# Sums over features as two rounded passes, stage 0 split from its PSUM banks, and another tail

## The diff under test

The sum of squares of stages 0 and 1 is left in two float32r tiles, the rounded sum and its remainder (last tile of the operands that the stage has used up), and goes through two float32r passes with a matrix of ones in float32r, in place of one float32 product. In stage 0 ScalarE and VectorE read the banks themselves and `work` is not written; the banks are freed by the square and the low part. In the last batch the carried scale is an approximate reciprocal root of ScalarE from the bank and one Newton step on VectorE, the token scales of tiles 2 and 3 are made in the same way, and tile 3 is finished and stored ahead of tile 2. The very first fold step runs its three passes one after the other over the four banks.

```
         ones = sb("ones", [P, P])
+        ones_r = sb("ones_r", [P, P], F32R)
         trig_col = sb("trig_col", [P, 3, 2 * L * KT])
...
+        def sum_parts(b, st):
+
+            return feature_h[st][:, KT - 1, :], feature_l[st][:, KT - 1, :]
+
         def sums(b, st, m):
...
         def x_source(bb):
             return amp if bb < 2 else path_t
+
+        TILES = [(b, st, i) for b in range(B) for st in range(STAGES) for i in range(NT)]
+        y_at = {t: n + 1 for n, t in enumerate(TILES)}
+        v_at = {t: n + 1 for n, t in enumerate(t for t in TILES if t[1])}
+        OUT_LAST = (0, 1, 3, 2)
...
                     load_stack(b + 2)
-                for i in range(NT):
-                    sp.wait_ge(out_done, b * NT + i + 1 + NT)
+                for n, i in enumerate(range(NT) if with_next else OUT_LAST):
+                    sp.wait_ge(out_done, b * NT + n + 1)
                     sp.dma_start(out[b, :, i, :], res[:, i, :]).then_inc(stored[i], 16)
...
             nc.gpsimd.memset(q_stack[:, :].bitcast(F32), 0.0).then_inc(const_done, 1)
-            nc.gpsimd.memset(ones[:, :], 1.0).then_inc(const_done, 1)
+            own.inc(nc.gpsimd.memset(ones[:, :], 1.0), pool)
+            nc.gpsimd.tensor_tensor(ones_r[:, :], ones[:, :], ones[:, :], ALU.mult).then_inc(const_done, 1)
             own.inc(nc.gpsimd.memset(minus_half[:, :], -0.5), pool)
             own.inc(nc.gpsimd.memset(eps_sum[:, :], D * EPS), pool)
             own.inc(nc.gpsimd.memset(newton_a[:, :], -0.5 * math.sqrt(D)), pool)
             own.inc(nc.gpsimd.memset(newton_b[:, :], 1.5 * math.sqrt(D)), pool)
-
-            nc.gpsimd.memset(corr[:, :], 0.0).then_inc(out_done, NT)
-            nc.gpsimd.memset(root[:, :], 0.0).then_inc(v_done, NT)
...
                                             ALU.add).then_inc(res_done, 1)
-                carried_scale(b)
+                if with_next:
+                    carried_scale(b)
                 token_scale(b, 0)
...
+            def high_source(b, st, m):
+
+                if st == 0:
+                    act.wait_ge(y_mm, y_at[b, st, m])
+                    return bank[Y_BANK + m][:, :], bias_col[:, 0, m:m + 1]
+                act.wait_ge(v_done, v_at[b, st, m])
+                return work[:, m, :], 0.0
+
             def z_high(b, st, m):
-                act.wait_ge(v_done, b * 16 + st * KT + m + 1 + NT)
-                nc.scalar.activation(feature_h[st + 1][:, m, :], work[:, m, :], ACT.Copy).then_inc(zhi, 1)
+                source, column = high_source(b, st, m)
+                nc.scalar.activation(feature_h[st + 1][:, m, :], source, ACT.Identity,
+                                     bias=column).then_inc(zhi, 1)
...
                     act.wait_ge(sq_done, b * NT)
-                nc.scalar.activation(squares[n % 2], work[:, m, :], ACT.Square).then_inc(squared, 1)
+                source, column = high_source(b, st, m)
+                nc.scalar.activation(squares[n % 2], source, ACT.Square, bias=column).then_inc(squared, 1)
...
                 act.wait_ge(sq_done, b * NT + i + 1)
-                nc.scalar.activation(root[:, n:n + 1], sumsq[:, n:n + 1], ACT.Sqrt,
+                nc.scalar.activation(root[:, n:n + 1], sumsq[:, n:n + 1], ACT.Abs_reciprocal_sqrt,
                                      bias=eps_sum[:, 0:1]).then_inc(rooted, 1)
+
+            def carried_root(b):
+
+                act.wait_ge(norm_mm, b * 3 + 3)
+                nc.scalar.activation(root[:, 2 * NT:3 * NT], bank[NORM_BANK][:, 0:NT],
+                                     ACT.Abs_reciprocal_sqrt).then_inc(rooted, 1)
...
                 else:
+                    carried_root(b)
                     for i in range(NT):
...
             def feature_out(b, st, m):
                 n = st * KT + m
-                dve.wait_ge(y_mm, b * 16 + n + 1)
+                dve.wait_ge(y_mm, y_at[b, st, m])
                 column = bias_col[:, st, m:m + 1]
-                if st == 0:
-                    dve.wait_ge(out_done, b * NT + m + 1)
+                if st == 1:
+                    if b:
+                        dve.wait_ge(out_done, (b - 1) * NT + m + 1)
                     if b == 0 and m >= 2:
                         dve.wait_ge(stage_done, 3 * KT + m + 1)
-                    nc.vector.tensor_scalar(work[:, m, :], bank[Y_BANK + m][:, :], column, None,
-                                            ALU.add).then_inc(v_done, 1)
                 else:
                     dve.wait_ge(squared, b * 12 + n - KT + 1)
                     dve.wait_ge(zlo, b * 12 + n - KT + 1)
-                    dve.wait_ge(tau_done, b * 2 + st)
-                    nc.vector.scalar_tensor_tensor(work[:, m, :], tau, column, bank[Y_BANK + m][:, :],
-                                                   ALU.mult, ALU.add).then_inc(v_done, 1)
+                dve.wait_ge(tau_done, b * 2 + st)
+                nc.vector.scalar_tensor_tensor(work[:, m, :], tau, column, bank[Y_BANK + m][:, :],
+                                               ALU.mult, ALU.add).then_inc(v_done, 1)
...
                     dve.wait_ge(norm_mm, b * 3 + st)
-                    last = nc.vector.scalar_tensor_tensor(sum_sq, sum_sq, EPS, squares[n % 2], ALU.mult, ALU.add)
+                    sum_h, sum_l = sum_parts(b, st - 1)
+                    own.inc(nc.vector.scalar_tensor_tensor(sum_sq, sum_l.bitcast(F32), EPS, squares[n % 2], ALU.mult,
+                                                           ALU.add), dve)
+                    last = nc.vector.scalar_tensor_tensor(sum_sq, sum_h.bitcast(F32), EPS, sum_sq, ALU.mult, ALU.add)
+                elif m == KT - 1 and st < 2:
+                    sum_h, sum_l = sum_parts(b, st)
+                    dve.wait_ge(added, sums(b, st, m) - 1)
+                    own.inc(nc.vector.tensor_tensor(sum_h, sum_sq, squares[n % 2], ALU.add), dve)
+                    own.inc(nc.vector.tensor_tensor(sum_sq, sum_sq, sum_h.bitcast(F32), ALU.subtract), dve)
+                    last = nc.vector.tensor_tensor(sum_l, sum_sq, squares[n % 2], ALU.add)
                 else:
                     dve.wait_ge(added, sums(b, st, m) - 1)
                     last = nc.vector.tensor_tensor(sum_sq, sum_sq, squares[n % 2], ALU.add)
                 last.then_inc(added, 1)
             def z_low(b, st, m):
-                dve.wait_ge(zhi, b * 12 + st * KT + m + 1)
-                nc.vector.tensor_tensor(feature_l[st + 1][:, m, :], work[:, m, :],
-                                        feature_h[st + 1][:, m, :].bitcast(F32), ALU.subtract).then_inc(zlo, 1)
+                dve.wait_ge(squared if st == 0 else zhi, b * 12 + st * KT + m + 1)
+                high, low = feature_h[st + 1][:, m, :], feature_l[st + 1][:, m, :]
+                if st == 0:
+                    nc.vector.scalar_tensor_tensor(low, bank[Y_BANK + m][:, :], bias_col[:, 0, m:m + 1],
+                                                   high.bitcast(F32), ALU.add, ALU.subtract).then_inc(zlo, 1)
+                else:
+                    nc.vector.tensor_tensor(low, work[:, m, :], high.bitcast(F32), ALU.subtract).then_inc(zlo, 1)
...
+            def newton(c, value, eps):
+
+                own.inc(nc.vector.scalar_tensor_tensor(corr[:, c], value, eps, root[:, c], ALU.add, ALU.mult), dve)
+                own.inc(nc.vector.scalar_tensor_tensor(corr[:, c], corr[:, c], -0.5 * math.sqrt(D), root[:, c],
+                                                       ALU.mult, ALU.mult), dve)
+                own.inc(nc.vector.scalar_tensor_tensor(rstd[:, c], corr[:, c], 1.5 * math.sqrt(D), root[:, c],
+                                                       ALU.add, ALU.mult), dve)
+
+            def carried_last(b):
+
+                dve.wait_ge(rooted, 1)
+                newton(slice(2 * NT, 3 * NT), bank[NORM_BANK][:, 0:NT], 0.0)
+
             def carried_sum(b):
...
             def token_out(b, i):
                 n = 3 * NT + i
-                dve.wait_ge(y_mm, b * 16 + n + 1)
-                dve.wait_ge(rho_done, b + 1)
+                dve.wait_ge(y_mm, y_at[b, STAGES - 1, i])
+                if b < B - 1:
+                    dve.wait_ge(rho_done, b + 1)
                 dve.wait_ge(squared, b * 12 + 2 * KT + i + 1)
...
             def gain_last(b, i):
-                dve.wait_ge(v_done, b * 16 + (STAGES - 1) * NT + i + 1 + NT)
+                dve.wait_ge(v_done, v_at[b, STAGES - 1, i])
                 nc.vector.tensor_tensor(turn[i], work[:, i, :], gb[:, 0, :], ALU.mult).then_inc(gained, 1)
             def scale_last(b, i):
                 n = (STAGES - 1) * NT + i
-                c = slice(n, n + 1)
-                dve.wait_ge(sq_done, b * NT + i + 1)
-                own.inc(nc.vector.tensor_scalar(var[:, c], sumsq[:, c], D * EPS, None, ALU.add))
-                dve.wait_ge(rooted, i - 1)
-                own.inc(nc.vector.reciprocal(root[:, c], root[:, c]), dve)
```

(49 more changed lines are left out.)

## What the kernel has to compute

```
for each of 4 batches, x is 512 tokens x 512 features:
    c   = x @ W.T + scaling[a] * (x @ A[a].T) @ Bm[a].T         # a = the batch's adapter
    amp = sigmoid(c @ amp_w + amp_b);  ph = tanh(c @ ph_w + ph_b) * pi
    h   = (cos(ph) + sin(ph)) * amp
    for l in range(2):
        ent = (h @ ent_w[l] + ent_b[l]) @ ent_pw[l] + ent_pb[l]
        h = layer_norm(h + ent, ln3_g[l], ln3_b[l])
        t[p] = h @ path_w[l, p] + path_b[l, p]
        h = layer_norm(h + sum_p t[p] * (cos(phase[l, p]) + sin(phase[l, p])), ln4_g[l], ln4_b[l])
    out = x + h
layer_norm(x, g, b) = (x - mean) * rsqrt(mean((x - mean)^2) + 1e-5) * g + b
```

## The kernel as it stood

| | |
|---|---|
| time, median of 3 runs | 443.58 us (441.71 to 443.76) |
| profiled execution | 441.23 us, span 439.4 us |
| granted TensorE clock | 0.995 |
| PE / PEld busy | 421.5 us (96%) / 339.1 us (77%) |
| DVE / ACT / POOL busy | 288.0 us (66%) / 248.8 us (57%) / 74.1 us (17%) |
| chain that ended last | PE 80%, DVE 10%, ACT 4%, issue 4%, POOL 1% |

### Its profile

How to read it: one execution, slowest core, us unless ns; L and a number is a source line. 1 busy time by engine, 2 the same in 40 slices (tenths; PEclk the granted TensorE clock), 3 DMA queues, 4 the chain that set the end, 5 groups by cost and what they waited for, 6 DMA issues and landing times.

```text
span 439.4 us, 5259 instructions
## 1 busy us (share of the span) xinstructions
PE 421.5 (96%) x1864; PEld 339.1 (77%) x1864; DVE 288.0 (66%) x422; ACT 248.8 (57%) x405; POOL 74.1 (17%) x124
## 2 busy tenths in 40 slices
PE   8999999999999998999999999999999999997990
PEld 7888887888888875777887687888768788875770
DVE  4767986785398877635558471747837274768765
ACT  6726644775975676577634647745356583343333
POOL 3250000120120500000033310023240002404011
PEclk9999999999999999999999999999999999999997
DMA  8774764484173420000001600000220000140002
GB/s 262 259 286 122 239 227 156 159 284 138 62 223 129 180 77 21 1 0 0 13 13 58 231 0 1 0 24 21 76 95 2 0 1 0 48 145 0 1 1 95
DMA packets 12846, 40.12 MB, mean 91 GB/s; under 512 B 2322, under 2 KB 2322, under 8 KB 11796
## 3 DMA queue, kind: packets, MB, share of 16 engines
q1 hardware_dynamic: 12820, 39.78, 26.4%
HBM read 34.53 MB, written 5.24 MB: 91 GB/s over the span
## 4 chain that ended last, share of the span: by engine, by line
PE 80%; DVE 10%; ACT 4%; issue 4%; POOL 1%; DVEq 0%; POOLq 0%
PE bank L1306 29%; PE bank L1168 25%; PE bank L1238 17%; DVE work L974 2%; ACT z_h L693 2%; PE bank L1242 2%; PE bank L1325 2%; DVE x_l L885 2%; PE bank L1155 1%; DVE raw L1043 1%; PE bank L1177 1%; PE bank L1218 1%; PE bank L1328 1%; DVE work L980 1%; ACT work L543 1%
## 5 line engine op out<-in xcount | busy, mean ns | idle before, releaser
L1306 PE MATMUL bank<-h_h,stage_h 128*128 128x512 f32 x128 | 52.4, 410 | 2.2 <-DVE h_l L1002 2.1
L1306 PE MATMUL bank<-h_l,stage_h 128*128 128x512 f32 x128 | 50.5, 395 | 0.0
L1306 PE MATMUL bank<-h_h,stage_l 128*128 128x512 f32 x128 | 50.5, 395 | 0.0
L1238 PE MATMUL bank<-x_h,mb_h 128*128 128x512 f32 x128 | 50.4, 394 | 0.0
L1238 PE MATMUL bank<-x_l,mb_h 128*128 128x512 f32 x128 | 49.9, 390 | 0.0
L1238 PE MATMUL bank<-x_h,mb_l 128*128 128x512 f32 x128 | 49.9, 390 | 0.0
L693 ACT ACTIVATE z_h<-work 128x512 fp32r<-128x512 f32 x32 | 20.1, 629 | 44.2 <-DVE work L974 26.3
L1014 DVE TENSOR_TENSOR fold<-bank,fold 128x512 f32<-128x512 f32 x8 | 5.5, 692 | 43.5 <-ACT fold L712 43.5
L455 POOL TENSOR_TENSOR corr<-var,newton_a 128x2 f32<-128x2 f32 (+1 forms) x11 | 4.5, 412 | 168.1 <-DVE var L1021 167.5
L1002 DVE TENSOR_TENSOR z_l<-work,z_h 128x512 fp32r<-128x512 f32 x32 | 22.1, 692 | 15.2 <-ACT z_h L693 13.8
L1306 PEld LDWEIGHTS bank<-h_h,stage_h 128*128 128x128 f32 x128 | 24.0, 188 | 10.0 <-DVE h_l L1002 3.0
(11 more groups left out here) (188 smaller groups left out, 1053.0 us busy)
## 6 DMA issues: line engine op xcount, KB each, us to landing
raw<-in_ent SPq DMA_DIRECT2D x24, 512.0 KB, 4.5
work<-in_ent SPq DMA_DIRECT2D x8, 512.0 KB, 4.5
raw<-in_xr SPq DMA_DIRECT2D x4, 1024.0 KB, 4.8
out<-raw SPq DMA_DIRECT2D x16, 256.0 KB, 2.6
raw<-in_path SPq DMA_DIRECT2D x6, 512.0 KB, 4.1
fold<-in_ap SPq DMA_DIRECT2D x8, 256.0 KB, 5.7
amp<-in_xt SPq DMA_DIRECT2D x2, 1024.0 KB, 5.1
path_t<-in_xt SPq DMA_DIRECT2D x2, 1024.0 KB, 5.8
```

Of the source, the lines that this page charges most:

```text
L1238: nc.tensor.matmul(dst, a[:, k, c], v[:, k, :], start=k == 0 and n == 0, stop=False)
L1306: last = nc.tensor.matmul(dst, a, v, start=k == 0 and p == 0, stop=k == KT - 1 and p == 2)
```

## Expected

TensorE's passes and few waits bound batches 0 to 2; a chain of normalisation, VectorE tiles and next stage bounds batch 3's end. -2.3 - 0.8 + 1.6 - 2.1 = -3.6 us: 440.0 us, range 437.4 to 442.6.

## Timing with the edit

New time over old: 0.9885, so faster.

| | before | after |
|---|---|---|
| time, median | 443.67 us (441.71 to 444.2, 4 runs) | 438.22 us (437.73 to 438.69, 4 runs) |
| ratio, 95% interval | | 0.9885 (0.9852 to 0.9918) |
| profiled execution, span | 441.23 us, 439.4 us | 438.49 us, 436.7 us |
| granted TensorE clock | 0.995 | 0.989 |
| PE / DVE / ACT / POOL busy, us | 421.5 / 288.0 / 248.8 / 74.1 | 421.1 / 294.5 / 249.0 / 74.3 |

The kernel became 1.15% faster; the forecast was 440.0 us. The kernel before takes either about 441.5 or about 443.6 us (of 13 runs made beside the first four experiments, seven lay from 441.30 to 441.83 and six from 443.28 to 444.14), for a reason that stays open, and its profiled execution is one of the short ones.

What follows compares the result with a forecast made beforehand.

Steps and rivals of the forecast that it cites:

- Six sum products in batches 0 to 2 give 0.39 us each, -2.3: TensorE, batches 0 to 2: two passes (0.47 us) replace a float32 product (0.86), 0.39 less on each of six: -2.3.
- VectorE brings p_stack about 0.4 us earlier in two batches, -0.8: Batches 1, 2: three operations for one cost +1.4, but four reads into work fall away; p_stack 0.4 earlier, twice: -0.8.
- Batch 3 loses 1.6, through one more VectorE operation in two stages and the rounding ahead of the second sum product: Batch 3's chain: operation of 0.68 twice, rounding 1.4 less 0.39 and 0.3 slack, first product 0.4 earlier: about +1.6 us.
- The tail gives 2.1: Kernel end: carried scale without copy and GpSimd -1.6 us, two last scales shorter -0.5; -2.1 in the sum.
- The earlier first fold step gains nothing, since the warm-up holds TensorE: Kernel start: the earlier first fold step was to gain nothing, because the warm-up holds TensorE.
- Slower, about 446, if the roundings are not paid for by the reads that fall away: Rival: roundings ahead of p_stack unpaid, TensorE stands 1.4 us longer in two batches, batch 3 loses double; about 446; slower 0.08.

Runs made afterwards that it cites:

- the first four experiments: Changed kernel with float32 product back in all batches (438.32 us), in batch 3 alone (437.2), tail of before back (440.0), stage 0 through work (448.65).

## Looking back

### Why the prediction was right, and where it was right by luck

**The main cause is the split of stage 0 from its banks.** With the split alone (and the new first fold step) the kernel took 439.04 us beside 443.4 (ratio 0.9909, 0.9876 to 0.9942); the whole change took 438.22 beside 443.67 (0.9885). A tile of stage 0 cost VectorE 1.4 us in place of 2.05, and no wait of TensorE was left in batches 0 to 2, which went from 365.85 to 361.39 us. Before, TensorE had waited 3.4 us there for VectorE: 2.3 for p_stack, the operand of the next batch's adapter product, and 1.1 for batch 0's first sum of squares; the first pass after such a wait took 0.47 us where others take 0.23. The rest of the gain is the tail: with the tail of before put back the changed kernel took 440.0 us, 1.8 more, and its last stretch 17.67 us in place of 16.08. The two worths, 4.4 and 1.8, do not add up exactly to the 5.5 of the whole.

**The two passes are worth nothing here.** With the float32 product put back the changed kernel took 438.32 us, which its runs (435.79 to 438.96) do not tell from 438.22. By the traces the passes gain 0.41 us in batches 0 to 2 and lose 0.7 in batch 3. Alone, with stage 0 copied to `work` as before, they made the kernel slower: 451.56 us beside 443.4. What they do depends on whether VectorE has room for the rounding ahead of p_stack.

Point by point, each step of the prediction first and then what was measured (stretches are those of the profiled executions):

- *Six sum products in batches 0 to 2 give 0.39 us each, -2.3.* Each product did shrink, from 0.86 us on the chain to two passes of 0.23. As the worth of this part the step failed: in batches 0 to 2 the kernel with the split and float32 sums took 361.39 us, with the two passes 360.98, so 0.41 remain. The rounding brought back waits of 0.41, 0.42 and 0.43 us (1.26), and a first pass of 0.5 in place of 0.23 behind each (some 0.7 in all); 2.3 less 2.0 is what is left.
- *VectorE brings p_stack about 0.4 us earlier in two batches, -0.8.* The direction was right: the two waits fell from 0.94 and 0.95 to 0.42 and 0.43, 1.0 in all. The term left out batch 0, where a wait of 0.38 for p_stack went and that for the sum fell from 1.11 to 0.41, another 1.1. This is most of why batches 0 to 2 took 4.9 us less and not 3.1. The prediction treated the split as what pays for the rounding; it was the gain itself.
- *Batch 3 loses 1.6, through one more VectorE operation in two stages and the rounding ahead of the second sum product.* It lost 2.7 in the trace (28.17 to 30.87 us from the first to the third sum product), and over half of that is a term the prediction lacked. The extra operation lengthened VectorE's second tile from 2.05 to 2.6 us in each of two stages, +1.1 (1.4 was counted). The second operation with which VectorE makes tau took 1.50 us in place of 0.91, +0.6; it ran beside GpSimd's additions in both kernels, and why it lost more in one stays open. The clock fell to 1.2 GHz behind the waits for the low parts (1.56 us the longest), and twelve passes took 4.60 us in place of 3.07, +1.5. The shorter products gave 0.5 back. The rounding, counted with 1.4, cost nothing in this trace: the sum was there at 406.8 us, and the slowed TensorE came to it at 407.2. The two hid each other: with the twelve passes at 3.07 us TensorE would have come at 405.8 and stood 1.0 us, an estimate from these rows, so the fall of the clock cost some 0.5 us beyond what the rounding would have cost without it.
- *The tail gives 2.1.* It gave 1.7. The carried scale went from 2.64 to 0.91 us, 1.7, much as forecast (1.6 was counted). The 0.5 of the two last scales came and was lost elsewhere: from VectorE's finishing of tile 0 to the end of its last operation the trace has 5.3 us in place of 5.9, but from the first token tile to that finishing 5.8 in place of 5.4, since GpSimd's second multiplication for the scales of the first two tiles took 0.66 us in place of 0.21. The last store ended 3.25 us after VectorE's last operation in place of 3.01.
- *The earlier first fold step gains nothing, since the warm-up holds TensorE.* It was not taken out by itself, but the traces leave it little: from the end of the warm-up passes to the end of the first fold's 96 passes they have 21.98 us before, 21.80 with the split alone and 22.20 in the changed kernel. The warm-up ended at 5.64 us before and at 6.58 in the changed kernel; that difference stood before any changed pass had run, and the kernel with the split alone, which has the new fold step, had 5.62.
- *Slower, about 446, if the roundings are not paid for by the reads that fall away.* That was the right rival: with stage 0 through work the changed kernel took 448.65 us. The 446 lay low by what the prediction did not know, the clock: in that kernel and with the passes alone each wait of 2.4 to 2.6 us was followed by 1.2 to 1.6 us of slower passes. It also counted two batches, while batch 0's first sum stood 2.6 us there in place of 1.1.

So the direction was right and the waits fell where the prediction looked for them, but the gain sat in the split, which it counted with only 0.8 us, and not in the passes, which it counted with 2.3; that the number came out near was in part luck. In the traces batches 0 to 2 gave 4.9 us and not 3.1, batch 3 lost 2.7 and not 1.6, and the tail gave 1.7 and not 2.1: two errors of 1.8 and 1.1 us went opposite ways. Together that is -3.9; the profiles differ by only 2.7, because the changed kernel's start, up to the fold's end, was 1.15 us longer. The medians differ by 5.5, and beside 13 other runs of the kernel before, with a median of 441.83 us, 438.22 would be just -3.6.

### What to carry to other kernels

A shorter instruction on the engine that bounds the kernel is worth only what the preparation of its operands leaves: ask which engine makes them, and whether the bound engine already waits for that engine. Here taking stage 0's copy away from VectorE was worth 4.4 us. Two cheaper passes on TensorE, fed by three operations in place of one, were worth nothing with that room, and without it the kernel became 8 us slower. Measure each part of a joint change alone and with its companion: the parts did not add.

### What the runs showed of the hardware that had not been expected

- Waits of TensorE cost more than their length here. With the passes alone a wait of 2.42 us was followed by a granted clock of 0.50 (1.2 GHz) and twelve passes of 4.35 us in place of 2.77. The Trainium skill ("TensorE: Matmul & The Clock Gate", section "What's actually happening") names the two levels and has idleness bring the lower one; the trace agrees on the levels, and the fall came behind a wait.
- The same waits do not always bring the fall. With the split alone TensorE waited three times for h_l, 2.6 us in all and 1.1 at most, and its twelve passes took 3.06 us; with split, float32 sums and the new tail the waits were the same and the passes took 4.62. What tells the two apart stays open.
- The warm-up at the start, the same 22 records in all eight profiled kernels, took from 4.10 to 5.06 us until the first fold pass.
- Beside GpSimd some of VectorE's operations slowed and others did not. While GpSimd added from 391.53 to 397.50 us in the changed kernel, an operation with two inputs in SBUF took 1.50 us (0.69 in the next stage, with GpSimd idle), and one with an input from a bank kept its 0.75:

```profile
391.53 5.97 POOL L487 TENSOR_TENSOR raw<-raw,fold 128x512 f32<-128x512 f32 x4 [12.21 <-DMA raw<-in_xr]
391.88 1.50 DVE L1054 TENSOR_TENSOR fold<-fold 128x512 f32<-128x512 f32 x1
...
395.22 0.75 DVE L1006 SCALAR_TENSOR_TENSOR work<-fold,bias_col,bank 128x512 f32<-128x512 f32 x1
```

The Trainium skill ("GPSIMD Engine Reference", section "1. Specifications") says that GpSimd shares its SBUF interfaces with VectorE and that VectorE's instructions with two SBUF inputs contend; the trace of the changed kernel, quoted here, agrees. How much is lost varied: the same operation beside the same additions took from 0.91 to 1.65 us in the eight traces.
